# Attention's product with v written turned, its inverse sums in the experts' weights

### What is the reference?

```python
rw = gating(n1)                                   # 8 gates per token
q, k, v = (einsum('btc,ech,bte->bth', n1, w, rw)  # H = 128
           for w in (q_proj, k_proj, v_proj))
scores = einsum('bth,bsh->bts', q, k) / sqrt(128)
scores = where(causal, scores, -inf)              # 2048 x 2048 for each of 2 sequences
attn = einsum('bts,bsh->bth', softmax(scores), v)
attn_out = einsum('bth,ehc,bte->btc', attn, o_proj, rw)   # 8 experts, 128 -> 256
hs = x + attn_out
```

### Which lines change?

The product with v exchanges its operands: v is the stationary one and the turned weights move, so that the result lies in PSUM with the head's channels on the partitions. ScalarE copies it straight to `aT`. The scaling of the output by the inverse sums and the turn of it on TensorE are gone. The inverse sum of a token is multiplied into its eight gates, in a new tile `rwn`, and `combine` takes its scalars from there.

```diff
@@ -1323,7 +1323,7 @@
                     wp = sb(ph, "wp", [P, NE * C])
                     pb = [sb(ph, f"pb{p}", [P, T]) for p in range(2)]
                     pT = [sb(ph, f"pT{p}", [P, NT, P]) for p in range(2)]
-                    at = [sb(ph, f"at{p}", [P, HD]) for p in range(2)]
+                    rwn = [sb(ph, f"rwn{p}", [P, NE]) for p in range(2)]
                     aT = [sb(ph, f"aT{p}", [P, P]) for p in range(2)]
                     cmask = sb(ph, "cmask", [P, P])
                     cmask_b = sb(ph, "cmask_b", [P, P], BF16)
@@ -1338,10 +1338,10 @@
                     NP = NE // PER
                     pss = psum(ph, "pss", [P, CH * BANK])
                     pst = psum(ph, "a_pst", [P, TPC, P])
-                    pso = psum(ph, "a_pso", [P, BANK])
+                    pso = psum(ph, "a_pso", [P, P])
                     psp = psum(ph, "psp", [P, 2, BANK])
-                    s_wp, s_mask, s_s, s_d, s_bias, s_e, s_tp, s_c, s_ri, s_pv, s_o, s_t, s_at, s_m, s_add = (
-                        sem("a_" + n) for n in ("wp", "mask", "s", "d", "bias", "e", "tp", "c", "ri", "pv", "o", "t", "at",
+                    s_wp, s_mask, s_s, s_d, s_bias, s_e, s_tp, s_c, s_ri, s_pv, s_rw, s_at, s_m, s_add = (
+                        sem("a_" + n) for n in ("wp", "mask", "s", "d", "bias", "e", "tp", "c", "ri", "pv", "rw", "at",
                                                 "m", "add"))
 
                     groups = [[(s, min(s + TPC, i % NT + 1)) for s in range(0, i % NT + 1, TPC)] for i in range(NTA)]
@@ -1395,14 +1395,10 @@
                             if i:
                                 pe.wait_ge(s_at, i)
                             for s in range(r + 1):
-                                last = nc.tensor.matmul(pso[:, 0:HD], pT[i % 2][:, s, :],
-                                                        va[:, (b * NT + s) * HD:(b * NT + s + 1) * HD],
+                                last = nc.tensor.matmul(pso[:], va[:, (b * NT + s) * HD:(b * NT + s + 1) * HD],
+                                                        pT[i % 2][:, s, :],
                                                         start=(s == 0), stop=(s == r))
                             last.then_inc(s_pv, 1)
-
-                        def turn_output(i):
-                            pe.wait_ge(s_o, i + 1)
-                            nc.tensor.transpose(pso[:, HD:HD + P], at[i % 2][:], ident[:]).then_inc(s_t, 1)
 
                         def project(i, n):
                             pe.wait_ge(s_at, i + 1)
@@ -1416,8 +1412,6 @@
                         for i in range(NTA + 2):
                             if i < NTA:
                                 scores(i)
-                            if i >= 2:
-                                turn_output(i - 2)
                             count = len(groups[i - 1]) if 1 <= i <= NTA else 0
                             for c in range(max(count, NP)):
                                 if c < count:
@@ -1437,10 +1431,10 @@
                             nc.scalar.activation(pT[i % 2][:, s0:s1, :], pst[:, 0:s1 - s0, :], ACT.Copy).then_inc(s_c, 1)
 
                         def keep_output(i):
-                            act.wait_ge(s_t, i + 1)
+                            act.wait_ge(s_pv, i + 1)
                             if i >= 2:
                                 act.wait_ge(s_m, (i - 1) * NP)
-                            nc.scalar.activation(aT[i % 2][:], pso[:, HD:HD + P], ACT.Copy).then_inc(s_at, 1)
+                            nc.scalar.activation(aT[i % 2][:], pso[:], ACT.Copy).then_inc(s_at, 1)
 
                         def exponents(i):
                             act.wait_ge(s_bias, i + 1)
@@ -1485,23 +1479,23 @@
                             dve.wait_ge(s_ri, 2 * i + 1)
                             nc.vector.reciprocal(rinv[:, i:i + 1], rsum[:, i:i + 1]).then_inc(s_ri, 1)
 
-                        def scale_output(i):
+                        def scale_gates(i):
                             dve.wait_ge(s_ri, 2 * i + 2)
-                            dve.wait_ge(s_pv, i + 1)
                             if i >= 2:
-                                dve.wait_ge(s_t, i - 1)
-                            nc.vector.tensor_scalar(at[i % 2][:], pso[:, 0:HD], rinv[:, i:i + 1], None,
-                                                    ALU.mult).then_inc(s_o, 1)
+                                dve.wait_ge(s_add, (i - 1) * NE)
+                            nc.vector.tensor_scalar(rwn[i % 2][:], rw[:, 0, i * NE:(i + 1) * NE], rinv[:, i:i + 1], None,
+                                                    ALU.mult).then_inc(s_rw, 1)
 
                         def combine(i, n):
                             dve.wait_ge(s_m, i * NP + n + 1)
+                            dve.wait_ge(s_rw, i + 1)
                             for x in range(PER):
                                 e = n * PER + x
                                 if e:
                                     dve.wait_ge(s_add, i * NE + e)
                                 nc.vector.scalar_tensor_tensor(
                                     out=tile(hs, i), in0=psp[:, n % 2, x * C:(x + 1) * C],
-                                    scalar=rw[:, 0, i * NE + e:i * NE + e + 1], in1=tile(hs, i),
+                                    scalar=rwn[i % 2][:, e:e + 1], in1=tile(hs, i),
                                     op0=ALU.mult, op1=ALU.add).then_inc(s_add, 1)
 
                         for i in range(NTA + 2):
@@ -1512,7 +1506,7 @@
                                     combine(i - 2, n)
                             if 1 <= i <= NTA:
                                 inverse_sum(i - 1)
-                                scale_output(i - 1)
+                                scale_gates(i - 1)
 
 
             with ExitStack() as ph:
```

### What did one profiled run look like?

One profiled execution on the slowest core, in us unless ns is written; L12 is line 12 of the kernel. 1 busy time (PEld: TensorE's weight loads), 2 busy tenths in 40 slices (PEclk: granted clock), 3 DMA queues, 4 the chain that ended last, 5 costly groups with the idle time before them and its releaser, 6 DMA issues. The chain is left out here.

```text
span 4211.8 us, 70198 instructions
## 1 busy us (share of the span) xinstructions
PE 3854.9 (92%) x25872; PEld 3169.6 (75%) x25872; DVE 3487.2 (83%) x4417; ACT 2869.1 (68%) x5797; POOL 2355.2 (56%) x550
## 2 busy tenths in 40 slices
PE   5599999999999866899999999998699988989999
PEld 2299999999999732899999999997455545556666
DVE  6799999999999787999999999997677555645543
ACT  3799999999999527899999999996111113333332
POOL 0089999999999600799999999997000000000000
PEclk8799999999999987999999999999899999999999
DMA  2122222222222201222222222222100000010000
GB/s 79 36 57 56 56 55 55 55 55 55 55 55 55 70 27 39 52 55 56 56 56 55 55 55 55 55 55 75 45 1 1 1 11 1 1 41 11 11 11 10
DMA packets 107324, 177.33 MB, mean 42 GB/s; under 512 B 9360, under 2 KB 31504, under 8 KB 107152
## 3 DMA queue, kind: packets, MB, share of 16 engines
q1 hardware_dynamic: 107152, 175.44, 16.7%
HBM read 161.78 MB, written 13.63 MB: 42 GB/s over the span
## 5 line engine op out<-in xcount | busy, mean ns | idle before, releaser
L869 POOL TENSOR_TENSOR hc<-hst,cbc 128x2048 f32<-128x2048 f32 x512 | 2333.9, 4559 | 584.9 <-DVE hst L889 579.7
L889 DVE TENSOR_TENSOR_SCAN hst<-dA,hlast,dBu 128x512 f32<-128x512 f32 x2048 | 2428.1, 1258 | 17.0 <-PE dBu L778 9.2
L831 ACT ACTIVATE dA<-xd,a_neg 128x512 f32<-128x512 f32 x2048 | 1304.8, 708 | 0.0
L778 PE MATMUL dBu<-dg,duT 128*128 128x128 f32 x8192 | 1252.1, 275 | 0.0
L778 PEld LDWEIGHTS dBu<-dg,duT 128*128 128x128 f32 x8192 | 1078.9, 192 | 0.0
L786 PE MATMUL yT<-ident,hc 128*128 128x128 f32 x8192 | 980.1, 273 | 8.4 <-POOL hc L869 8.4
L786 PEld LDWEIGHTS yT<-ident,hc 128*128 128x128 f32 x8192 | 912.9, 141 | 9.4 <-POOL hc L869 9.4
L776 PE MATMUL dBu<-ident,dBT 128*128 128x128 f32 x4096 | 812.5, 280 | 79.3 <-DVE hst L889 56.0
L823 ACT ACTIVATE dBT<-duT,bT 128x512 f32<-128x512 f32 x1024 | 684.1, 715 | 131.8 <-PE dBu L778 130.9
L776 PEld LDWEIGHTS dBu<-ident,dBT 128*128 128x128 f32 x4096 | 490.4, 141 | 177.5 <-DVE hst L889 166.3
L1123 PE MATMUL psq<-wq,n1T 128*128 128x384 f32 x1024 | 349.3, 492 | 5.5 <-DVE q_acc L1278 5.5
(11 more groups left out here) (216 smaller groups left out, 2735.9 us busy)
## 6 DMA issues: line engine op xcount, KB each, us to landing
cbc<-c_dram SPq DMA_DIRECT2D x256, 512.0 KB, 5.0
u_dram<-u SPq DMA_DIRECT2D x8, 1024.0 KB, 4.5
ur<-u_dram SPq DMA_DIRECT2D x8, 1024.0 KB, 6.8
resid<-in_x SPq DMA_DIRECT2D x8, 512.0 KB, 7.5
w<-in_w SPq DMA_DIRECT2D x4, 1024.0 KB, 10.1
out<-resid SPq DMA_DIRECT2D x8, 512.0 KB, 2.9
wq<-in_qkv SPq DMA_DIRECT2D x6, 512.0 KB, 7.8
wmod<-in_wmod SPq DMA_DIRECT2D x1, 1536.0 KB, 6.8
```

Of the source, the lines that this page charges most:

```text
L778: last = nc.tensor.matmul(dst, duT[:, c * TPC + i, cols], dg[q][:, i - NC, :], start=True, stop=True)
L831: nc.scalar.activation(dA[k % 2][:, m, :], xd[:, m, c * BANK:(c + 1) * BANK], ACT.Exp, scale=a_neg[:, m, n:n + 1]).then_inc(s_dA, 1)
L869: nc.gpsimd.tensor_tensor(hc[w][:], hst[k % HR][:], cbc[r][:, w, :].unsqueeze(1) .to_broadcast([P, ND, BANK]), ALU.mult).then_inc(s_hc, 1)
L889: nc.vector.tensor_tensor_scan(hst[k % HR][:, m, :], dA[q][:, m, :], dBu[f][:, j, :], hlast[:, m, n:n + 1], ALU.mult, ALU.add).then_inc(s_ ...
```

### How long did it take before?

| | before |
|---|---|
| time, median of 3 runs | 4218.58 us |
| lowest, highest | 4215.94, 4219.26 us |
| the profiled execution's time | 4213.63 us |
| its span | 4211.8 us |
| TensorE busy | 3854.9 us, 92% |
| VectorE busy | 3487.2 us, 83% |
| ScalarE busy | 2869.1 us, 68% |
| mean granted TensorE clock | 0.964 |
| attention stage, first to last score product and combination | about 3414 to 3727 us |

### Did it help?

The edit hardly moved the run time (-0.23%).

| | before | after |
|---|---|---|
| time, median of 10 runs each, same chip | 4216.12 us | 4206.69 us |
| lowest to highest | 4213.96 to 4219.26 | 4203.86 to 4208.91 |
| ratio, 95% interval | | 0.9977 [0.9968, 0.9985] |
| span of the profiled execution | 4211.8 us | 4207.1 us |
| attention stage in it | 317.64 us | 308.34 us |

The kernel became 9.4 us faster, 0.23%. The attention stage is counted here from its first score product (3409.93 us before, not 3414) to the first instruction of the stage behind it, the memset of `n_rank`. It became 9.30 us shorter, which is the whole difference. The two spans differ by only 4.7 us because the code ahead of the stage, the same in both, took 5.0 us longer in the profiled execution of the changed kernel. Over all kernels of this study the attention stage begins anywhere from 3409.9 to 3414.9 us.

What follows compares the result with a forecast made beforehand. The prediction took TensorE's sequence to bound the attention stage. Gains of 0.7 us in long tiles, 5.4 us in short ones and 4.2 us in the remaining ones sum to 10.3 us, for a forecast of 4208.3 us, range 4202 to 4214.

Steps and rivals of the forecast that it cites:

- Only what shortens TensorE's sequence counts.: Attention stage: TensorE leads, busy 36.8 of 40 us from 3480, so only a shorter TensorE sequence gains time.
- The product keeps its price.: Product with v: its operands stay 128x128 after the exchange, so it is given its old price.
- The named risk: Product with v: v stationary costs 20 ns more per pass, 10.9 us, ending at 4229 us; slower by over 0.2%: 0.03.
- 15.5 us stand around the turn, and not all of it stays.: TensorE around the turn: waits of 5.6 and 6.7 us plus 32 turns, 3.2 us, are all that could be won.
- In the long tiles the transposes wait 28.3 us for the copy of the turned weights.: Long tiles: 14 waits, 28.3 us, in a chain not passing through the turn; an earlier start only lengthens them.
- The long tiles give back nearly all, 0.7 us stay for 14 of them.: 14 long tiles: counted at 0.05 us each, 0.7 us together.
- In the tile at 3572 us the projection starts 1.2 us earlier, and VectorE, idle for 1.07 us, follows.: Short tile at 3572: without the detour, projection about 1.2 us earlier; VectorE, which idled 1.07 us for it, follows.
- Six short tiles give 0.9 us each, 5.4 us.: Six tiles like the one at 3572: a real gain of 0.9 us each, 5.4 us.
- The remaining twelve give 0.35 us each, 4.2 us.: The twelve tiles that are neither the 14 long nor the six short: 0.35 us each, 4.2 us.
- 128x8 scaling at 0.15 us, from the reciprocal.: Added scaling of gates per tile: estimated at 0.15 us from the like-sized reciprocal, waiting for no product.
- the other two: The gains counted for the 14 long tiles, 0.7 us, and for the six short tiles, 5.4 us.

### Why was the prediction right, and where its terms were off?

The main cause of the measured gain is the removal of a round trip that stood between the product with v and the projection: product, scaling on VectorE, turn on TensorE, copy on ScalarE. In a short tile (one that sees few keys) of the kernel before, the last score product stood at 3571.69 us, and the round trip followed it:

```profile
3572.32 0.35 DVE L1493 TENSOR_SCALAR at<-a_pso,rinv 128x128 f32<-128x128 f32 x1
...
3572.73 0.33 PE L1405 MATMUL a_pso<-ident,at 128*128 128x128 f32 x1 [0.82 <-DVE at L1493]
...
3573.10 0.28 ACT L1443 ACTIVATE aT<-a_pso 128x128 f32<-128x128 f32 x1 [5.91 <-PE a_pso L1405]
...
3573.43 0.30 PEld L1411 LDWEIGHTS psp<-wp,aT 128*128 128x128 f32 x2 [0.39 <-ACT aT L1443]
```

In the changed kernel ScalarE's copy of that tile was done 0.17 us before the last score product began. With that round trip put back as waits and idle turns, and everything else of the change kept, the stage took 317.77 us, against 317.64 us before the change and 308.34 us after it. Put back in steps, the turns' place on TensorE gave back 2.52 us, the copy behind scores and turn 3.73 us more, and VectorE's hop, with its waits for the product and for VectorE's earlier work, the last 3.18 us. Without the distance from tile 0 to 1, where the rising clock scatters by 0.9 us, the three are 2.58, 3.29 and 3.54 us, so none of the last two can be called the largest. The split hangs on the order of the steps, because the parts overlap: TensorE's wait for VectorE alone, put back into the changed kernel, cost 1.08 us (1.60 us without that distance).

- *Only what shortens TensorE's sequence counts.* Right for the long tiles: idle turns put into the changed kernel took back 0.99 us in them, all that they had gained. In the shortest ones VectorE is the other half of a loop with TensorE: eight combinations, 4.43 us in a block, and before the change a wait for the projection that feeds them. From tile 16 to 17 VectorE alone now sets the pace: the idle turns cost nothing there (5.71 us with and without them).
- *The product keeps its price.* Right: 66.6 us for its 544 records before and after. The named risk, 20 ns more for each pass and 4229 us, did not come.
- *15.5 us stand around the turn, and not all of it stays.* Right: 9.30 us were gained, 60% of it. A wait that stands in the table of waits isn't a gain until the tile's other chain has been looked at.
- *In the long tiles the transposes wait 28.3 us for the copy of the turned weights.* The row was misread: it is `PEld a_pst <- ACT pb`, the wait for the exponentials themselves; the wait for the copies of turned weights is another row, `PE a_pst <- ACT pT`, 17.2 us before and 18.1 us after. Neither chain passes through the output's turn, so the conclusion held.
- *The long tiles give back nearly all, 0.7 us stay for 14 of them.* They kept 0.98 us (tile 7 to 14 and 23 to 30). The wait for the exponentials grew from 28.3 to 29.3 us, as forecast.
- *In the tile at 3572 us the projection starts 1.2 us earlier, and VectorE, idle for 1.07 us, follows.* Behind the last score product it started 1.57 us earlier, 0.17 us instead of 1.74 us, and VectorE's idle time went to nothing. The distance from tile 16 to 17 became 1.25 us shorter. The first transposes, said to stand 0.8 us behind the last score product, stood 0.89 us behind its end.
- *Six short tiles give 0.9 us each, 5.4 us.* The six largest gains, the tail among them, sum to 5.65 us; they were picked here by their size, so the agreement of the sum is the weaker for it. With the whole change for ten tiles around them alone, and the old code for 22, the stage kept 7.36 of the 9.30 us (7.01 of 9.37 us without the distance from tile 0 to 1).
- *The remaining twelve give 0.35 us each, 4.2 us.* This is the mis-sized term: they gave 2.66 us, 0.22 us each, and eight of them, the tiles of medium length (tile 3 to 7 and 19 to 23), only 1.31 us together. No working was given for the 0.35 us; it is about what the turn's place (0.1 us) and the wait for `aT` (0.2 us) come to if both count in full. The runs show that it is mostly the place: idle turns alone, put into the changed kernel, took back 0.87 of the 1.31 us. The kernel before, in a medium tile:

```profile
3610.39 0.30 PEld L1411 LDWEIGHTS psp<-wp,aT 128*128 128x128 f32 x2 [0.17 <-ACT aT L1443]
...
3610.55 0.60 ACT L1437 ACTIVATE pT<-a_pst 128x512 f32<-128x512 f32 x1 [0.22 <-PE a_pst L1389]
...
3611.26 0.34 PEld L1389 LDWEIGHTS a_pst<-ident,pb 128*128 128x128 f32 x3 [0.58 <-issue]
```

and the changed kernel in the same one:

```profile
3608.17 0.30 PEld L1407 LDWEIGHTS psp<-wp,aT 128*128 128x128 f32 x2
...
3608.54 0.60 ACT L1431 ACTIVATE pT<-a_pst 128x512 f32<-128x512 f32 x1 [2.00 <-PE a_pst L1389]
...
3609.25 0.31 PEld L1389 LDWEIGHTS a_pst<-ident,pb 128*128 128x128 f32 x3 [0.78 <-issue]
```

The projection starts earlier, but the second group of transposes starts 0.71 us behind the start of ScalarE's copy of the first group, in both. From projection to transposes it was 0.87 us and is 1.08 us, so 0.21 us of the head start is given back; from the mask's product to the projection it had been 0.32 us (0.71 and 0.39 us). Adding nothing but the turns to the changed kernel costs 0.11 us in this tile (8.17 against 8.06 us from tile 21 to 22), of the 0.14 us that the change gained there.

- *128x8 scaling at 0.15 us, from the reciprocal.* It takes 0.23 us. VectorE has 0.12 us less to do for each tile instead of 0.20 us.

The sum was 10.3 us and 9.4 us were measured. The twelve tiles' term was 1.5 us too large, the other two 0.5 us too small together. The absolute time forecast, 4208.3 us, started from 4218.58 us, the median of three runs, where ten runs gave 4216.12 us; that the time came out 1.6 us below the forecast while the gain was smaller than forecast is this difference. On which side of 0.2% the gain lies isn't settled either: 0.23%, with an interval from 0.15% to 0.32%. How much of the gain from tile 16 to 17, where VectorE sets the pace, is that shorter scaling wasn't tried.

### What carries over to other kernels?

Before giving a result a scaling and a turn of its own, ask whether the product can be written with exchanged operands and the row's factor moved into a factor that is applied later anyway; the exchange cost nothing here (66.6 us either way), and it took two of four hops between engines (TensorE to VectorE and back) out of a loop. Look for the gain where the tile is short: there the latency of such a chain isn't hidden by other work, and 10 of 32 tiles gave three quarters of the gain. Where a wait goes, look for the next thing that the same engine waits for before crediting all of it: of 15.5 us of waits and work around the turn 9.3 us were gained.

### What did the runs show of the hardware?

A 128x128 float32 turn has a record of 0.28 us, but in the middle of TensorE's stream it delays what follows by about 0.11 us; 32 of them cost 2.52 us. The Trainium skill, "TensorE: Matmul & The Clock Gate", section "Part 4: PE-mode transpose", gives about 275 ns for a 128x128 turn in bf16 inside a kernel. The trace, in float32, agrees on the length of one: 29 of the 32 idle turns have records of 278 to 281 ns. As an estimate from the page's figure, 32 turns one after the other's end would take 8.8 us; 2.52 us were added, mostly because the greater part of a turn's record lies beside those of its neighbours.

One hop between engines was short by itself: VectorE's scaling before the change ended at 3572.67 us and the turn's weight load began at 3572.73 us. The place in an engine's order cost more: letting ScalarE's copy start beside the next scores and not behind them and a turn was worth 3.3 to 3.7 us, with not one operation less.

The stage starts at a lower granted clock in every kernel. Ahead of its first score product TensorE had almost nothing to do for 7 us (busy at most 0.31 us); the clock was 1.00 (2.4 GHz) ahead of that, 0.50 (1.2 GHz) in the first 8 us of the stage in all eight profiled executions, and 1.00 again from 12 us on. When it rose differs from one to another: from 8 to 10 us into the stage it was 0.66 in the one with the shortest distance from tile 0 to 1 (9.05 us), and 0.50 in the one with the longest (9.95 us), where it was still 0.85 in the next 2 us. In the short tiles later on, the distance from 17 to 18 is 5.98 us in both kernels that have the whole change there.
